# An attention recommender on one core: the dense part between residual and output, copies ahead of the relu, twins loaded in parts, later sums, store by GpSimd

## The chip, the cores and the metric

The kernel runs on one core of a Trainium2 chip. The metric is device time in microseconds (us) for one whole run over 16,384 examples. TensorE is called PE here, ScalarE ACT, VectorE DVE, GpSimd POOL and SyncE SP.

## The reference, cut to what matters

```python
emb = emb_tables[arange(26), sparse_idx]              # 26 rows of 64 per example
att = emb
for l in range(3):                                    # interacting layers, 2 heads of 32
    q, k, v = heads(att @ Wq[l]), heads(att @ Wk[l]), heads(att @ Wv[l])
    out = softmax(q @ k.T) @ v                        # 26 x 26 scores per example and head
    att = relu(join(out) + att @ Wres[l])
h = relu(concat(dense, emb.flat) @ dnn_W1 + dnn_b1)   # 13 + 1664 -> 256
h = relu(h @ dnn_W2 + dnn_b2)                         # 256 -> 128
y = sigmoid(relu(X @ lin_W + lin_b) + concat(att.flat, h) @ out_W)
```

All of it is fp32.

## The kernel before, in words

The batch is cut into 64 iterations of 256 examples. An iteration has 24 units: 3 layers (l) of 8 chunks (c) of 32 examples. The program of each engine is a list of slots, written out by hand. In slot s an engine does the work of several units at different stages: unit s+7 is projected to q and k (PROJ), unit s+5 gets its scores (SCORE), unit s+4 its softmax (PROB), unit s+1 its values (VALUE), and unit s its residual, output and relu. The hardware loop runs from slot 10 to slot 33, and slots 24 to 33 are called slots 0 to 9 of the next turn below. Each engine works strictly through its list; semaphores tie the lists together.

What an engine does in one slot, in this order:

- PE: projections into `qk_ps` (L362, L365); values into `v_ps` (L380); residual into `o_ps` (L394); output `o_ps` (L406), which needs `pt_bd` landed; scores `s_ps` (L420), which need `k_bd` landed and the subtraction of the scores before (`sub_done`), as `s_ps` has one bank. Then the dense part: in slots 10 to 16 the transposes of gathered rows (L435, two in slot 16, four in the others), in slots 17 to 23 and 0 to 6 two products each of the first dense layer (L456, L459), in slot 8 the second dense layer (L469) and the final sums (L480 to L487), nothing in slots 7 and 9. The projection of slots 1 to 16 reads `x`, which the relu of the slot before wrote; that of slots 17 to 23 and 0 reads `x0`.
- ACT: exp (L500), copy of q and k to `qk_sb` (L507), copy of v (L513), in slots 7 and 9 the relus of the dense part (L521, L529), relu of the output into `x` (L543), then in slots 10 to 16 the copies of the transposed embeddings to `by_field` and `x0` (L556, L557).
- DVE: row maximum (L591) and subtraction (L593) of unit s+5; row sum, reciprocal, product and 32x32 transposes (L600 to L610) of unit s+4; in slots 20 to 23 and 0 to 3 a sum over fields of `weighed` into `att_sb` (L619); in slot 9 the sigmoid (L624 to L629).
- SP: in even slots four DMAs that spread k into `k_bd` (L227) for two units at once, issued when `qk_sb` of the second is there, and behind them four that spread the probabilities into `pt_bd` (L239). The scores that need this `k_bd` are those of the next slot, the outputs that need this `pt_bd` those two slots on. In slots 15 and 17, four DMAs each that turn `by_field` into the "twins" `x_dnn` (L250: eight twins, L258: five). In slot 10 the indices of a later iteration, in slot 12 `x_den`, in slot 9 the store of `result` (L277), which waits for DVE, and `x_all`.
- POOL: for each iteration 52 indirect DMAs that gather the rows (L329), in seven groups, and among them `weigh(c)` (L304), the product of the attention output with its weights: c = 0 ahead of group 4, 1 and 2 ahead of group 5, 3 ahead of group 6, 4 to 7 behind. `weighed` has two buffers, so `weigh(c)` waits for DVE's sum of c-2. The gathers of an iteration begin when its indices have landed.

Of the kernel before, what the change touches and what calls it, by code (L numbers as in the profile page):

```python
# [31 lines left out]
TWINS = FIELDS // 2  # L32
EARLY_TWINS = 8
EARLY_SLOT, LATE_SLOT = 15, 17
PRODUCTS = 2 * (TWINS + 1)
# [3 lines left out]
H1_SLOT, L2_SLOT, H2_SLOT = 7, 8, 9  # L39
WEIGH, FINAL_SLOT, SIGMOID_SLOT = 4, 8, 9  # L40
TURN = 10
# [5 lines left out]
def interacting_attention_recommender(nc, table, idx, offs, xt, wq, wk, wv, wr, w1, b1, w2, b2,  # L47
# [8 lines left out]
    with ctx:  # L56
# [6 lines left out]
        def sem(name):  # L63
            return ctx.enter_context(nc.semaphore(name))
# [71 lines left out]
        x0_ready = sem("x0_ready")  # L136
        early_loaded = sem("early_loaded")
        late_loaded = sem("late_loaded")
        qk_done, qk_ready = sem("qk_done"), sem("qk_ready")
# [17 lines left out]
        denom_ready, result_ready = sem("denom_ready"), sem("result_ready")  # L157
        stored = sem("stored")

# [36 lines left out]
        def _(sp):  # L196
# [20 lines left out]
            def slot(it, s):  # L217
# [23 lines left out]

                i, there = turn(it, s, EARLY_SLOT, ahead=1)
                if there:
                    wait(sp, x0_ready, i * GROUPS + EARLY_TWINS // 2)
                    sp.sem_inc(sp_cleared, 1)
                    wait(sp, dnn_done, i)
                    sp.sem_inc(sp_cleared, 1)
                    for e, half in enumerate(halves):
                        for t in range(2):
                            sp.dma_start(x_dnn[halves[t], 0:EARLY_TWINS, e, :],  # L250
                                          by_field[half, t:2 * EARLY_TWINS:2, :]).then_inc(early_loaded, 16)
                i, there = turn(it, s, LATE_SLOT, ahead=1)
                if there:
                    wait(sp, x0_ready, (i + 1) * GROUPS)
                    sp.sem_inc(sp_cleared, 1)
                    for e, half in enumerate(halves):
                        for t in range(2):
                            sp.dma_start(x_dnn[halves[t], EARLY_TWINS:, e, :],  # L258
                                          by_field[half, 2 * EARLY_TWINS + t::2, :]).then_inc(late_loaded, 16)

# [13 lines left out]
                if there:  # L274
                    wait(sp, result_ready, i + 1)
                    sp.sem_inc(sp_cleared, 1)
                    sp.dma_start(out[i], result[:, :]).then_inc(stored, 16)  # L277
                    if not isinstance(i, int) or i + 1 < ITERATIONS:
                        wait(sp, final_done, i + 1)
                        sp.sem_inc(sp_cleared, 1)  # L280
                        sp.dma_start(x_all[:, :, :], xt[i + 1]).then_inc(x_all_loaded, 16)


            sp.sem_inc(stored, 16)
            over_slots(sp, slot)
            sp.wait_ge(idx_loaded, 16 * (ITERATIONS + 1))
            sp.wait_ge(stored, 16 * (ITERATIONS + 1))

        @block.gpsimd
        def _(pool):  # L290
# [19 lines left out]
            def gather(it, first, weighing):  # L310
# [8 lines left out]
                for g in range(GROUPS):  # L319
# [7 lines left out]
                    for f in range(FIELDS)[fields_of[g]]:  # L327
                        for e, half in enumerate(halves):
# [3 lines left out]
                            ).then_inc(gathered[g], 16)  # L332

            gather(0, True, False)
            gather(1, False, False)
            with pool.Fori(2, ITERATIONS) as it:
                gather(it, False, True)
                for c in range(4, CHUNKS):
                    weigh(it - 2, c)
            for it in range(ITERATIONS - 2, ITERATIONS):  # L340
                for c in range(CHUNKS):
                    weigh(it, c)

        @block.tensor
        def _(pe):
# [3 lines left out]
            def slot(it, s):  # L349
# [47 lines left out]

                i, u, n, there = unit(it, s)
                if there:
                    wait(pe, v_ready, n + 1)  # L400
                    wait(pe, pt_landed[u // 2 % 2], i * (UNITS // 4 * 64) + (u // 4 + 1) * 64)
                    for g in range(QUADS):
                        t, at = divmod(g, QUADS // SETS)
                        for b in range(BLOCKS):
                            e, h = divmod(b, HEADS)
                            last = pe.matmul(o_ps[quads[b ^ (t * HEADS)], t, at * QCOLS:(at + 1) * QCOLS],  # L406
                                             v_sb[u % VSLOTS][:, e, g, HD * h:HD * h + HD],
                                             pt_bd[u // 2 % 2][:, :, u % 2, g * BLOCKS + b, 0:FIELDS], start=False, stop=True,
                                             skip_group_check=True)
                    last.then_inc(o_done, 1)  # L410


                i, u, n, there = unit(it, s + SCORE)
                if there:
                    wait(pe, k_landed[u // 2 % 2], i * (UNITS // 4 * 64) + (u // 4 + 1) * 64)
                    wait(pe, sub_done, n)
                    for p in range(CHUNK):
                        g, a = divmod(p, 4)
                        queries = qk_sb[:, u % QSLOTS, :, :].rearrange("p k n -> p (k n)")[:, p * FIELDS:p * FIELDS + FP]
                        last = pe.matmul(s_ps[quads[a], 0, g * QCOLS:(g + 1) * QCOLS], queries,  # L420
                                         k_bd[u // 2 % 2][:, :, u % 2, p * FIELDS:(p + 1) * FIELDS], start=True, stop=True)
                    last.then_inc(s_done, 1)


                for g in range(GROUPS):
# [13 lines left out]
                for k in range(PRODUCTS // PER_SLOT):  # L439
                    at = DNN_SLOT + k  # L440
                    i, there = turn(it, s, at % UNITS, ahead=1 - at // UNITS)
                    if there:
                        if k == 0:
                            wait(pe, x0_ready, (i + 1) * GROUPS)
                            pe.wait_ge(dnn_w_loaded, DNN_LOADS)
                            wait(pe, early_loaded, (i + 1) * 64)
                            wait(pe, x_den_loaded, (i + 1) * 16)
                            wait(pe, h2_ready, i)
                        if k == EARLY_TWINS // PER_SLOT:
                            wait(pe, late_loaded, (i + 1) * 64)  # L450
                        for product in range(PER_SLOT * k, PER_SLOT * k + PER_SLOT):
# [21 lines left out]
                if there:  # L473
# [12 lines left out]
                    for e in range(2):  # L486
                        last = pe.matmul(lin_ps, lw_sb[:, e, :], x_all[:, e, :], start=e == 0, stop=e == 1)  # L487
                    last.then_inc(final_done, 1)

            over_slots(pe, slot)  # L490

        @block.scalar
        def _(act):
            act.wait_ge(buf_zeroed, 7)

            def slot(it, s):
# [35 lines left out]
                if there:  # L532
                    wait(act, final_done, i + 1)
                    act.activation(lin[:, :], td_ps[0:2, 0, 3 * PAIRS:4 * PAIRS], ACT.Relu, bias=lb_sb[:, 0:1]).then_inc(lin_ready, 1)

                i, u, n, there = unit(it, s)
                if there:
# [3 lines left out]
                    if l == 0 and not (isinstance(i, int) and i == 0):  # L541
                        wait(act, weighed_done, (i - 1) * CHUNKS + (c + 1))
                    act.activation(x[:, c, :, 0:FIELDS].rearrange("p (t n) f -> p t n f", t=SETS),  # L543
                                   o_ps[:, :, 0:SCOLS].rearrange("p t (n f) -> p t n f", f=FIELDS), ACT.Relu).then_inc(x_ready, 1)


                for g in range(GROUPS):
                    i, there = turn(it, s, EMBED_SLOT + g, ahead=1)
                    if there:
                        fields = fields_of[g]  # L550
                        wide = (fields.stop - fields.start) * PAIRS
                        wait(act, xt_done, i * GROUPS + (g + 1))
                        if g == 0:
                            wait(act, early_loaded, i * 64)
                            wait(act, late_loaded, i * 64)
                        act.activation(by_field[:, fields, :].rearrange("p f n -> p (f n)"), td_ps[:, 0, 0:wide], ACT.Copy)  # L556
                        act.activation(x0[:, :, :, fields].rearrange("p c n f -> p (c n) f"),  # L557
                                       td_ps[:, 0, 0:wide].rearrange("p (f n) -> p n f", n=PAIRS), ACT.Copy).then_inc(x0_ready, 1)

# [8 lines left out]
        def _(dve):  # L568
# [17 lines left out]
            def slot(it, s):  # L586
# [35 lines left out]
                if there:  # L622
                    wait(dve, lin_ready, i + 1)
                    dve.tensor_tensor(logit[:, :], td_ps[0:2, 0, 2 * PAIRS:3 * PAIRS], lin[:, :], ALU.add).then_inc(logit_ready, 1)  # L624
                    wait(dve, expneg_ready, i + 1)
                    dve.tensor_scalar(denom[:, :], expneg[:, :], 1.0, None, ALU.add).then_inc(denom_ready, 1)
                    wait(dve, denom_ready, i + 1)
                    wait(dve, stored, (i + 1) * 16)
                    dve.reciprocal(result[:, :], denom[:, :]).then_inc(result_ready, 1)  # L629
# [38 lines left out]
```

## Time and profile before

| | |
|---|---|
| time, median of 3 runs | 8321.69 us (8304.11 to 8333.36) |
| profiled execution: time, span | 8348.46 us, 8346.7 us |
| PE, DVE, ACT, POOL busy | 84%, 64%, 49%, 45% of the span |
| mean granted TensorE clock | 0.942 of full speed |
| DMA engines | 118 GB/s on average |
| one turn of the loop (24 slots) in the stretch shown below | 128.36 us |

A busy PE is not a PE at its peak, as matmuls are pipelined and their ends modelled. A pair is an even slot and the odd slot behind it, here measured from the end of the scores of the slot ahead of it to the end of the scores of its odd slot.

### The profile page before, as it was taken

The page shows a single profiled execution, that of the slowest core. Times are in us where ns is not written, and L with a number is a line of the kernel's source. Part 1 is how long each engine was busy: PE and PEld are TensorE (multiplying, and loading weights), DVE is VectorE, ACT ScalarE, POOL GpSimd, SP SyncE. Part 2 cuts the span into 40 slices and gives each one's busy share as a digit, 9 for nine tenths or more (in the row PEclk, how much of TensorE's full clock was granted, in tenths as well). Part 3 has the DMA queues.
Part 4 walks back from the last instruction along what each step waited for, and adds up shares of the span by engine and source line. Part 5 has one row for each costly group of instructions (what it writes and reads, how often), then busy time and mean ns, then how long its engine had stood idle before and what let it go on. Part 6 is the DMA issues. An engine that isn't in the chain of part 4 may idle for free.

```text
span 8346.7 us, 417934 instructions
## 1 busy us (share of the span) xinstructions
PE 6984.7 (84%) x178304; PEld 4832.2 (58%) x178304; DVE 5370.9 (64%) x9929; ACT 4112.3 (49%) x7361; POOL 3787.1 (45%) x3912
## 2 busy tenths in 40 slices
PE   5888888888888888888888888888888888888888
PEld 3555555555555555555555655555555555555555
DVE  4666666666666666666666666666666666666666
ACT  3455454454554545545445454454554544545444
POOL 6453443534535445344354453544534445344350
PEclk9999999999999999999999999999999999999999
DMA  4455554554545545455455554554545545555454
GB/s 104 112 126 116 118 123 111 122 118 117 122 111 124 121 110 127 114 120 121 112 122 118 117 122 111 123 121 110 126 111 118 122 113 123 121 115 124 110 123 102
DMA packets 741694, 981.27 MB, mean 118 GB/s; under 512 B 173609, under 2 KB 588598, under 8 KB 740150
## 3 DMA queue, kind: packets, MB, share of 16 engines
q1 hardware_dynamic: 633654, 846.79, 43.1%
q0 software_dynamic: 106496, 109.26, 6.5%
q8 instruction: 1534, 25.13, 1.4%
q14 instruction: 10, 0.08, 0.0%
HBM read 116.47 MB, written 0.07 MB: 14 GB/s over the span
## 4 chain that ended last, share of the span: by engine, by line
POOL 27%; PE 23%; issue 16%; SPq 14%; DMA 11%; ACT 4%; DVE 3%; POOLq 0%; ACTq 0%; DVEq 0%
POOL rows L329 24%; SPq L227 9%; DMA k_bd<-qk_sb 8%; PE s_ps L420 5%; PE qk_ps L362 4%; PE o_ps L406 4%; PE td_ps L456 4%; SPq L239 4%; POOL weighed L304 3%; DMA pt_bd<-pt_sb 3%; ACT qk_sb L507 3%; PE v_ps L380 2%; PE o_ps L394 1%; SPq L250 1%; PE td_ps L435 1%
## 5 line engine op out<-in xcount | busy, mean ns | idle before, releaser
L329 POOL DMA_INDIRECT rows<-in_table,idx_now x3328 | 3200.6, 962 | 1201.0 <-issue 943.7
L591 DVE TENSOR_REDUCE row_max<-s_ps 128x16 f32<-128x416 f32 x1536 | 905.1, 589 | 2241.4 <-PE s_ps L420 2177.5
L420 PE MATMUL s_ps<-k_bd,qk_sb 128*32 128x104 f32 x49152 | 1510.7, 263 | 767.5 <-DMA k_bd<-qk_sb 613.6
L500 ACT ACTIVATE e_sb<-e_sb 128x416 f32<-128x416 f32 x1536 | 846.0, 551 | 2410.7 <-DVE e_sb L593 2372.6
L420 PEld LDWEIGHTS s_ps<-k_bd,qk_sb 128*32 128x32 f32 x49152 | 1215.6, 113 | 906.8 <-DMA k_bd<-qk_sb 724.8
L362 PE MATMUL qk_ps<-x,w_k 64*64 64x416 f32 x6144 | 1491.2, 562 | 259.3 <-issue 148.7
L406 PE MATMUL o_ps<-pt_bd,v_sb 128*32 128x104 f32 x49152 | 1489.6, 260 | 163.4 <-DMA pt_bd<-pt_sb 113.2
L380 PEld LDWEIGHTS v_ps<-w_v,x 64*64 64x64 f32 x49152 | 1083.6, 141 | 757.6 <-issue 756.7
L406 PEld LDWEIGHTS o_ps<-pt_bd,v_sb 128*32 128x32 f32 x49152 | 1118.1, 111 | 682.1 <-issue 620.0
L365 PE MATMUL qk_ps<-x,w_q 64*64 64x416 f32 x6144 | 1490.8, 563 | 0.0
L507 ACT ACTIVATE qk_sb<-qk_ps 128x832 f32<-128x832 f32 x1536 | 1318.7, 859 | 329.2 <-PE qk_ps L365 296.6
L316 POOL TENSOR_TENSOR idx_now<-idx_in,offs_sb 128x52 int32<-128x52 int32 x64 | 23.6, 369 | 2946.4 <-DMA idx_in<-in_idx 2943.2
L610 DVE STREAM_TRANSPOSE pt_sb<-p_sb 128x512 f32<-128x512 f32 x1536 | 1092.8, 711 | 93.2
L380 PE MATMUL v_ps<-w_v,x 64*64 64x64 f32 x49152 | 1065.2, 224 | 99.0 <-issue 99.0
L543 ACT ACTIVATE x<-o_ps 128x416 f32<-128x416 f32 x1536 | 801.3, 522 | 623.0 <-PE o_ps L406 589.2
L456 PE MATMUL td_ps<-x_dnn,w_emb 128*128 128x256 f32 x3328 | 1036.5, 434 | 0.1
L605 DVE TENSOR_TENSOR p_sb<-e_sb,row_inv 128x416 f32<-128x416 f32 x1536 | 978.5, 637 | 58.8 <-DVE row_inv L602 0.3
L513 ACT ACTIVATE v_sb<-v_ps 128x512 f32<-128x512 f32 x1536 | 913.9, 595 | 78.6 <-PE v_ps L380 75.4
L593 DVE TENSOR_TENSOR e_sb<-s_ps,row_max 128x416 f32<-128x416 f32 x1536 | 908.0, 591 | 52.4
L600 DVE TENSOR_REDUCE row_sum<-e_sb 128x16 f32<-128x416 f32 x1536 | 882.5, 575 | 0.0
L394 PE MATMUL o_ps<-x,w_r 64*64 64x208 f32 x12288 | 878.8, 348 | 2.1 <-issue 1.1
L304 POOL TENSOR_TENSOR weighed<-x,ow_att_sb 128x416 f32<-128x416 f32 x512 | 562.1, 1098 | 404.3 <-ACT x L543 183.2
(42 smaller groups left out, 3909.5 us busy)
## 6 DMA issues: line engine op xcount, KB each, us to landing
pt_bd<-pt_sb SPq DMA_DIRECT2D x3072, 128.0 KB
k_bd<-qk_sb SPq DMA_DIRECT2D x3072, 104.0 KB
x_dnn<-by_field SPq DMA_DIRECT2D x256, 256.0 KB
rows<-in_table,idx_now POOLq DMA_INDIRECT x3328
x_dnn<-by_field SPq DMA_DIRECT2D x256, 160.0 KB
x_all<-in_xt SPq DMA_DIRECT2D x64, 39.0 KB
idx_in<-in_idx SPq DMA_DIRECT2D x65, 26.0 KB, 1.8
w_emb<-in_w SPq DMA_DIRECT2D x2, 832.0 KB
```

The costliest lines, as they stand in the source:

```text
L329: pool.indirect_dma_start(out=rows[:, f, half], out_offset=None, in_=table, in_offset=bass.IndirectOffsetOnAxis(ap=idx_now[:, 2 * f + e:2 ...
L362: pe.matmul(qk_ps[halves[1 - e], 1, 0:COLS], w_k[half, l, :], src[half, c, :, 0:FIELDS], start=True, stop=True)
L365: last = pe.matmul(qk_ps[half, 0, 0:COLS], w_q[half, l, :], src[half, c, :, 0:FIELDS], start=True, stop=True)
L380: last = pe.matmul(v_ps[halves[r], e, g * EMB:(g + 1) * EMB], src[half, c, 4 * g + 2 * r:4 * g + 2 * r + 2, :], w_v[half, l, :], start=Tru ...
L394: pe.matmul(o_ps[halves[e ^ t], t, 0:SCOLS], w_r[half, l, :], src[half, c, t * SET:(t + 1) * SET, 0:FIELDS], start=True, stop=False, skip_ ...
L406: last = pe.matmul(o_ps[quads[b ^ (t * HEADS)], t, at * QCOLS:(at + 1) * QCOLS], v_sb[u % VSLOTS][:, e, g, HD * h:HD * h + HD], pt_bd[u // ...
L420: last = pe.matmul(s_ps[quads[a], 0, g * QCOLS:(g + 1) * QCOLS], queries, k_bd[u // 2 % 2][:, :, u % 2, p * FIELDS:(p + 1) * FIELDS], star ...
L456: last = pe.matmul(into, w1_emb[:, t, hidden], x_dnn[:, t, :, :].rearrange("p e n -> p (e n)"), start=t == 0, stop=False)
L507: act.activation(qk_sb[:, u % QSLOTS, :, :], qk_ps[:, :, 0:COLS], ACT.Copy).then_inc(qk_ready, 1)
L513: act.activation(v_sb[u % VSLOTS][:, :, :, :].rearrange("p e g n -> p e (g n)"), v_ps[:, :, 0:QUADS * EMB], ACT.Copy).then_inc(v_ready, 1)
L605: dve.tensor_tensor(p_sb[:, :, 0:FIELDS], e[:, :, :], row_inv[:, :].unsqueeze(2).to_broadcast(wide), ALU.mult).then_inc(p_ready, 1)
L610: dve.transpose(pt_sb[u // 2 % 2][:, u % 2, :, :], p_sb[:, :, :]).then_inc(pt_done, 1)
```

## The change

Six edits. (1) PE: outputs and scores move from the place behind the residual to the end of the slot, so that the dense part stands between residual and output. (2) ACT: the copies to `by_field` and `x0` move ahead of the relu of their slot. (3) The twins are loaded in three parts (four, four and five twins) in slots 13, 15 and 17 with 19, instead of eight in slot 15 and five in slot 17; PE waits for a part ahead of its first product. (4) DVE's sums L619 come three slots later, in slots 23 and 0 to 6. (5) The store of `result` is issued by POOL ahead of its gathers and waited for behind them. (6) SP's wait for `result_ready` in slot 9 goes with it.

```diff
-EARLY_TWINS = 8
-EARLY_SLOT, LATE_SLOT = 15, 17
+TWIN_FROM = (0, 4, 8, TWINS)
+TWIN_SLOTS = ((13, 13, 13, 13), (15, 15, 15, 15), (17, 17, 19, 19))
-WEIGH, FINAL_SLOT, SIGMOID_SLOT = 4, 8, 9
+WEIGH, FINAL_SLOT, SIGMOID_SLOT = 7, 8, 9
...
 @block.sync
-                i, there = turn(it, s, EARLY_SLOT, ahead=1)
-                if there:
-                    wait(sp, x0_ready, i * GROUPS + EARLY_TWINS // 2)
-                    sp.sem_inc(sp_cleared, 1)
-                    wait(sp, dnn_done, i)
-                    sp.sem_inc(sp_cleared, 1)
-                    for e, half in enumerate(halves):
-                        for t in range(2):
-                            sp.dma_start(x_dnn[halves[t], 0:EARLY_TWINS, e, :],
-                                          by_field[half, t:2 * EARLY_TWINS:2, :]).then_inc(early_loaded, 16)
...
+                for k, slots in enumerate(TWIN_SLOTS):
+                    part = slice(TWIN_FROM[k], TWIN_FROM[k + 1])
+                    for d, at in enumerate(slots):
+                        i, there = turn(it, s, at, ahead=1)
+                        if there:
+                            e, t = divmod(d, 2)
+                            if d == 0:
+                                wait(sp, x0_ready, i * GROUPS + (part.stop + 1) // 2)
+                                sp.sem_inc(sp_cleared, 1)
+                                wait(sp, dnn_done, i)
+                                sp.sem_inc(sp_cleared, 1)
+                            sp.dma_start(x_dnn[halves[t], part, e, :],
+                                         by_field[halves[e], 2 * part.start + t:2 * part.stop:2, :]).then_inc(twin_loaded[k], 16)
...
-                    wait(sp, result_ready, i + 1)
-                    sp.sem_inc(sp_cleared, 1)
-                    sp.dma_start(out[i], result[:, :]).then_inc(stored, 16)
...
 @block.gpsimd
+            def store(it):
+                wait(pool, result_ready, it + 1)
+                pool.sem_inc(cleared, 1)
+                pool.dma_start(out[it], result[:, :]).then_inc(stored, 16)
+
+            def is_stored(it):
+                pool.wait_ge(stored, (it + 1) * 16)
+                pool.sem_inc(result_free, 1)
...
-            with pool.Fori(2, ITERATIONS) as it:
+            gather(2, False, True)
+            for c in range(4, CHUNKS):
+                weigh(0, c)
+            with pool.Fori(3, ITERATIONS) as it:
+                store(it - 3)
                 gather(it, False, True)
+                is_stored(it - 3)
                 for c in range(4, CHUNKS):
                     weigh(it - 2, c)
...
 @block.tensor     (the blocks of outputs L406 and scores L420 stand behind the dense part, word for word)
-                            wait(pe, early_loaded, (i + 1) * 64)
-                        if k == EARLY_TWINS // PER_SLOT:
-                            wait(pe, late_loaded, (i + 1) * 64)
+                        for part in range(3):
+                            if k == TWIN_FROM[part] // PER_SLOT:
+                                wait(pe, twin_loaded[part], (i + 1) * 64)
...
 @block.scalar     (the block of the relu L543 stands behind the copies L556 and L557, word for word)
-                            wait(act, early_loaded, i * 64)
-                            wait(act, late_loaded, i * 64)
+                            for k in range(3):
+                                wait(act, twin_loaded[k], i * 64)
...
 @block.vector
-                    wait(dve, stored, (i + 1) * 16)
+                    wait(dve, result_free, i + 1)
```

## Rows read from the trace of the kernel before

**Rows 1.** Waits of PE, whole span: who waits for what, us in total, times, longest.
```profile
PE s_ps L420 <- DMA k_bd<-qk_sb: 613.6, 404, 4.9
...
PE s_ps L420 <- DVE e_sb L593: 144.7, 83, 5.3
PE o_ps L406 <- DMA pt_bd<-pt_sb: 113.2, 174, 3.2
...
PE qk_ps L362 <- ACT x L543: 49.8, 135, 0.5
```

**Rows 2.** One loop turn in windows; pairs 10, 12, 14, 16, 18, 20+22, 0, 2, 4+6, 8.
```profile
core 0: us, PE busy (x) PEld busy (x) DVE busy (x) ACT busy (x) POOL busy (x), PEclk, DMA share, GB/s
6613.45:6627.33 13.88, 9.86 (x230) 6.99 (x230) 7.78 (x15) 6.01 (x12) 0.00 (x0) 0.75 0.28 62
6627.33:6636.90 9.57, 8.15 (x234) 5.83 (x234) 6.46 (x12) 6.67 (x13) 4.53 (x6) 1.00 0.51 130
6636.90:6645.85 8.95, 7.86 (x233) 5.58 (x234) 6.46 (x12) 6.45 (x12) 6.82 (x8) 1.00 0.50 124
6645.85:6660.43 14.58, 8.75 (x231) 6.08 (x231) 6.46 (x12) 6.37 (x12) 10.92 (x13) 0.88 0.85 190
6660.43:6671.30 10.87, 10.40 (x234) 6.78 (x233) 6.46 (x12) 4.85 (x8) 8.43 (x9) 0.85 0.64 141
6671.30:6690.28 18.98, 17.70 (x465) 12.33 (x465) 14.45 (x27) 9.64 (x16) 13.78 (x15) 1.00 0.50 129
6690.28:6701.03 10.75, 9.07 (x233) 6.07 (x233) 5.90 (x12) 3.34 (x6) 7.94 (x9) 1.00 0.54 129
6701.03:6714.15 13.12, 10.71 (x234) 6.93 (x233) 9.28 (x17) 5.68 (x11) 6.63 (x7) 0.87 0.30 65
6714.15:6731.55 17.40, 17.40 (x464) 12.09 (x464) 13.39 (x25) 10.13 (x18) 0.00 (x0) 1.00 0.51 111
6731.55:6741.81 10.26, 8.96 (x240) 6.35 (x240) 6.46 (x12) 5.27 (x11) 0.00 (x0) 1.00 0.53 116
```

**Rows 3.** Timeline of slot 6: start, duration, engine, line, operation, tiles, shape, idle before.
```profile
6722.82 0.59 DVE L591 TENSOR_REDUCE row_max<-s_ps 128x16 f32<-128x416 f32 x1 [0.85 <-PE s_ps L420]
...
6724.07 0.55 ACT L500 ACTIVATE e_sb<-e_sb 128x416 f32<-128x416 f32 x1 [1.35 <-DVE e_sb L593]
...
6724.74 0.86 ACT L507 ACTIVATE qk_sb<-qk_ps 128x832 f32<-128x832 f32 x1
...
6725.78 3.12 SPq L227 DMA_DIRECT2D k_bd<-qk_sb  x4
```

**Rows 4.** Timeline of SP's queue in slot 12.
```profile
6630.46 2.59 SPq L227 DMA_DIRECT2D k_bd<-qk_sb  x4
```

**Rows 5.** Timeline of SP's queue in slots 15 and 16, and of PE in slot 17.
```profile
6646.35 4.27 SPq L250 DMA_DIRECT2D x_dnn<-by_field  x4
6650.89 3.67 SPq L227 DMA_DIRECT2D k_bd<-qk_sb  x4
...
6658.82 1.62 PE L420 MATMUL s_ps<-k_bd,qk_sb 128*32 128x104 f32 x32 [4.03 <-DMA k_bd<-qk_sb]
```

**Rows 6.** Timeline of POOL and DVE: `weigh` of c = 2, 3 and 4, and the sum for c = 3.
```profile
6685.32 1.09 POOL L304 TENSOR_TENSOR weighed<-x,ow_att_sb 128x416 f32<-128x416 f32 x1 [0.48 <-POOL weighed L304]
...
6697.12 1.10 POOL L304 TENSOR_TENSOR weighed<-x,ow_att_sb 128x416 f32<-128x416 f32 x1
...
6703.93 1.09 POOL L304 TENSOR_TENSOR weighed<-x,ow_att_sb 128x416 f32<-128x416 f32 x1
...
6698.26 0.59 DVE L619 TENSOR_REDUCE att_sb<-weighed 128x16 f32<-128x416 f32 x1 [4.00 <-POOL weighed L304]
```

**Rows 7.** Timeline of PE and ACT: transposes of slot 10, copy of slot 12, dense product of slot 8.
```profile
6623.44 0.66 PE L435 MATMUL td_ps<-ident,rows 128*128 128x128 f32 x4
...
6627.96 0.60 ACT L556 ACTIVATE by_field<-td_ps 128x512 f32<-128x512 f32 x1 [0.53 <-PE td_ps L435]
...
6736.16 1.13 PE L469 MATMUL td_ps<-h,w_sb 128*128 128x256 f32 x4
```

More of the change, by code:

```diff
@@ L136, in interacting_attention_recommender @@
         x0_ready = sem("x0_ready")
-        early_loaded = sem("early_loaded")
-        late_loaded = sem("late_loaded")
+        twin_loaded = [sem(f"twin_loaded{k}") for k in range(3)]
         qk_done, qk_ready = sem("qk_done"), sem("qk_ready")
@@ L157, in interacting_attention_recommender @@
         denom_ready, result_ready = sem("denom_ready"), sem("result_ready")
-        stored = sem("stored")
+        stored, result_free = sem("stored"), sem("result_free")
         cleared, sp_cleared, pe_cleared = (sem(n) for n in ("cleared", "sp_cleared", "pe_cleared"))
@@ L239, in slot @@
                         sp.dma_start(pt_bd[pair][quad, a, :, :, :], pt_sb[pair][quad, :, :, :]).then_inc(pt_landed[pair], 16)
-                i, there = turn(it, s, EARLY_SLOT, ahead=1)
-                if there:
-                    wait(sp, x0_ready, i * GROUPS + EARLY_TWINS // 2)
-                    sp.sem_inc(sp_cleared, 1)
-                    wait(sp, dnn_done, i)
-                    sp.sem_inc(sp_cleared, 1)
-                    for e, half in enumerate(halves):
-                        for t in range(2):
-                            sp.dma_start(x_dnn[halves[t], 0:EARLY_TWINS, e, :],
-                                          by_field[half, t:2 * EARLY_TWINS:2, :]).then_inc(early_loaded, 16)
-                i, there = turn(it, s, LATE_SLOT, ahead=1)
-                if there:
-                    wait(sp, x0_ready, (i + 1) * GROUPS)
-                    sp.sem_inc(sp_cleared, 1)
[L256 to L259, printed above, removed]
+                for k, slots in enumerate(TWIN_SLOTS):
[11 more added lines that the diff above has]
+                                         by_field[halves[e], 2 * part.start + t:2 * part.stop:2, :]).then_inc(twin_loaded[k], 16)
                 i, there = turn(it, s, TURN, ahead=2)
@@ L274, in slot @@
                 if there:
-                    wait(sp, result_ready, i + 1)
-                    sp.sem_inc(sp_cleared, 1)
-                    sp.dma_start(out[i], result[:, :]).then_inc(stored, 16)
                     if not isinstance(i, int) or i + 1 < ITERATIONS:
@@ L281, in slot @@
                         sp.dma_start(x_all[:, :, :], xt[i + 1]).then_inc(x_all_loaded, 16)
-            sp.sem_inc(stored, 16)
             over_slots(sp, slot)
             sp.wait_ge(idx_loaded, 16 * (ITERATIONS + 1))
-            sp.wait_ge(stored, 16 * (ITERATIONS + 1))
         @block.gpsimd
@@ L332, in gather @@
                             ).then_inc(gathered[g], 16)
+            def store(it):
[5 more added lines that the diff above has]
+                pool.sem_inc(result_free, 1)
+            pool.sem_inc(result_free, 1)
             gather(0, True, False)
             gather(1, False, False)
-            with pool.Fori(2, ITERATIONS) as it:
+            gather(2, False, True)
[3 more added lines that the diff above has]
+                store(it - 3)
                 gather(it, False, True)
+                is_stored(it - 3)
                 for c in range(4, CHUNKS):
                     weigh(it - 2, c)
+            store(ITERATIONS - 3)
+            is_stored(ITERATIONS - 3)
             for it in range(ITERATIONS - 2, ITERATIONS):
@@ L342, in _ @@
                     weigh(it, c)
+                store(it)
+                is_stored(it)
         @block.tensor
@@ L395, in slot @@
                                       start=True, stop=False, skip_group_check=True)
[L398 to L422, printed above, removed]
                 for g in range(GROUPS):
@@ L488, in slot @@
                     last.then_inc(final_done, 1)
+                i, u, n, there = unit(it, s)
+                if there:
+                    wait(pe, v_ready, n + 1)
+                    wait(pe, pt_landed[u // 2 % 2], i * (UNITS // 4 * 64) + (u // 4 + 1) * 64)
+                    for g in range(QUADS):
+                        t, at = divmod(g, QUADS // SETS)
+                        for b in range(BLOCKS):
+                            e, h = divmod(b, HEADS)
+                            last = pe.matmul(o_ps[quads[b ^ (t * HEADS)], t, at * QCOLS:(at + 1) * QCOLS],
+                                             v_sb[u % VSLOTS][:, e, g, HD * h:HD * h + HD],
+                                             pt_bd[u // 2 % 2][:, :, u % 2, g * BLOCKS + b, 0:FIELDS], start=False, stop=True,
+                                             skip_group_check=True)
+                    last.then_inc(o_done, 1)
+                i, u, n, there = unit(it, s + SCORE)
+                if there:
+                    wait(pe, k_landed[u // 2 % 2], i * (UNITS // 4 * 64) + (u // 4 + 1) * 64)
+                    wait(pe, sub_done, n)
+                    for p in range(CHUNK):
+                        g, a = divmod(p, 4)
+                        queries = qk_sb[:, u % QSLOTS, :, :].rearrange("p k n -> p (k n)")[:, p * FIELDS:p * FIELDS + FP]
+                        last = pe.matmul(s_ps[quads[a], 0, g * QCOLS:(g + 1) * QCOLS], queries,
+                                         k_bd[u // 2 % 2][:, :, u % 2, p * FIELDS:(p + 1) * FIELDS], start=True, stop=True)
+                    last.then_inc(s_done, 1)
             over_slots(pe, slot)
@@ L534, in slot @@
                     act.activation(lin[:, :], td_ps[0:2, 0, 3 * PAIRS:4 * PAIRS], ACT.Relu, bias=lb_sb[:, 0:1]).then_inc(lin_ready, 1)
+                for g in range(GROUPS):
+                    i, there = turn(it, s, EMBED_SLOT + g, ahead=1)
+                    if there:
+                        fields = fields_of[g]
+                        wide = (fields.stop - fields.start) * PAIRS
+                        wait(act, xt_done, i * GROUPS + (g + 1))
+                        if g == 0:
+                            for k in range(3):
+                                wait(act, twin_loaded[k], i * 64)
+                        act.activation(by_field[:, fields, :].rearrange("p f n -> p (f n)"), td_ps[:, 0, 0:wide], ACT.Copy)
+                        act.activation(x0[:, :, :, fields].rearrange("p c n f -> p (c n) f"),
+                                       td_ps[:, 0, 0:wide].rearrange("p (f n) -> p n f", n=PAIRS), ACT.Copy).then_inc(x0_ready, 1)
                 i, u, n, there = unit(it, s)
@@ L544, in slot @@
                                    o_ps[:, :, 0:SCOLS].rearrange("p t (n f) -> p t n f", f=FIELDS), ACT.Relu).then_inc(x_ready, 1)
[L547 to L553, printed above, removed]
-                            wait(act, early_loaded, i * 64)
-                            wait(act, late_loaded, i * 64)
-                        act.activation(by_field[:, fields, :].rearrange("p f n -> p (f n)"), td_ps[:, 0, 0:wide], ACT.Copy)
-                        act.activation(x0[:, :, :, fields].rearrange("p c n f -> p (c n) f"),
-                                       td_ps[:, 0, 0:wide].rearrange("p (f n) -> p n f", n=PAIRS), ACT.Copy).then_inc(x0_ready, 1)
                 i, there = turn(it, s, SIGMOID_SLOT, ahead=-1)
```

## The prediction, as put on record

> **What bounds the kernel now.** I read the waits of PE first, then one turn of the loop in windows, then the timeline of each kind of pair. PE is busy 84% of the span, and what it waits for is above all `k_bd` ahead of the scores, then DVE's subtraction ahead of the scores, then `pt_bd` ahead of the outputs [rows 1]. The windows show where [rows 2]: pairs 4+6 run without any idle time of PE (17.40 busy of 17.40 us), pairs 20+22 lose 1.28 us, but pair 16 takes 14.58 us with 8.75 busy, pairs 0 and 2 lose 1.68 and 2.41 us, and behind each long stall the granted clock is under 1.00 (0.88 and 0.85 in pairs 16 and 18, 0.87 in pair 2, 0.75 in pair 10, where the loop turns round).
>
> Under these stalls lies one loop, which the reader should see in slot 6 [rows 3]. The scores of slot 5 end at 6722.75; then DVE's maximum (6722.82) and subtraction, ACT's exp (6724.07), and behind it on the same engine the copy of q and k (6724.74), then the first `k_bd` issue (6725.78): 3.03 us from scores to issue. In slot 12, where POOL gathers, the first issue is at 6630.46 and the scores that need it start at 6635.98 (the window's end less 0.92 us of scores), so issue to landing is 5.52 us [rows 2, 4]. A pair can't be shorter than 3.03 + 5.52 + 0.92 = 9.47 us with gathers beside it; the windows of pair 12 (9.57), pair 14 (8.95) and of pairs 20+22 (9.49 each) lie about there. Where POOL rests it can be shorter: pairs 4+6 take 8.70 each.
>
> **The change part by part.** The sum is made pair by pair against the turn of 128.36 us.
>
> *Dense part ahead of the outputs.* One would think that each wait for `k_bd` shrinks by a slot's dense work, about 1.1 us (four dense matmuls of slot 8 take 1.13 [rows 7]). It doesn't: between the ends of two pairs' scores PE has two slots of dense work, before the change and after it, only rotated, and the loop of 3.03 us starts at the end of the scores wherever the dense part stands. The copy of q and k stands behind exp on ACT, so an earlier projection doesn't help it. I book nothing for the floor of 9.47 us; bounds are minus 0.1 (the copy now waits for exp alone) and plus 0.1. In slot 8 the outputs wait 0.65 us for `pt_bd` (mean of the 174 waits [rows 1]); the second dense layer and the final sums now lie ahead of them and cover it. Pair 10 gets the transposes of slot 11 into its window beside those of slot 10, plus 0.66 us [rows 7]; its loop edge is untouched, and `k_bd` has slack there.
>
> *The relu loses its cover.* The next projection needs the relu of this slot in slots 1 to 16. Where PE has no dense work in between it waits 0.37 us (49.8 us over 135 times, two slots a turn [rows 1]). This now holds in slots 0 to 6 and 8 too. In pairs at the floor this wait lies inside the wait for `k_bd` and costs nothing; in pair 4 it costs 2 x 0.35, in pair 8 0.35, since nothing else is late there. Pair 6 had two dense parts in its window and now has one, so PE alone would need about 8.0 us (8.70 less 1.1 plus 0.35); the floor without gathers, at most 8.7, decides.
>
> *Copies ahead of the relu.* Two copies of 0.60 us [rows 7] in slots 10 to 15 now stand between the copy of v and the relu. ACT is busy 6.45 us in the two slots of pair 14 [rows 2], 3.2 each, and begins 1.3 us behind the scores (6724.07 less 6722.75 [rows 3]); with 0.3 to reach PE, the projection of the slot after starts 4.8 us behind them, and the next scores end 3.9 us (PE's 7.86 busy in pair 14, halved [rows 2]) behind a projection. Two slots thus take 4.8 + 3.9 = 8.7 us, under the floor of 9.47, so it is hidden by the wait for `k_bd`; if that cover is gone, 4.4 less 3.9 us in five slots, 2.5 us a turn. Slot 17 no longer waits for its last copy; that too goes into the floor.
>
> *Twins in parts.* In slot 15 SP issues four DMAs in 4.27 us, so `k_bd` of slot 16 is issued at 6650.89, 5.04 us behind the scores instead of 3.03, and takes 7.93 us to land instead of 5.52; PE idles 4.03 us and its clock halves for the scores (1.62 us) [rows 5]. The same number of DMAs with half the bytes now goes out in slot 13 and in slot 15, and two each of 160 KB in slots 17 and 19. Four issues of 128 KB lie between the 2.59 us of four `k_bd` and the 4.27 us; I take 3.5, so `k_bd` of slot 16 is 0.6 us late, and half of the added landing time, 0.6 to 1.2 us, of which 0.65 is booked. Pair 16: 9.47 + 0.6 + 0.65 = 10.7. Pair 14, where SP isn't blocked: 9.6. Pair 18, without the slow clock and the blocked queue: 9.5. Bounds for pair 16: 9.5 (no cost) and 14.58 (nothing gained). A rule that speaks against it is in the Trainium skill (DMA: Bandwidth & Descriptors, "Measured (HBM→SBUF...)"): batch DMAs to a MiB, since small ones run far under the peak. It would make 12 smaller DMAs dearer in total than 8. The same page's section "Why small descriptors are slow (HBM only)" exempts SBUF to SBUF, which these are. No row here shows either rule apart.
>
> *Sums three slots later, and POOL.* DVE now reaches L619 for c = 3 in slot 23 and waits 4.00 us for `weigh` of c = 3, which POOL runs behind eight gathers at 6697.12 [rows 6]; the scores of slot 1, then of slot 2, are late. The later place takes this away from pairs 0 and 2, but it makes a new wait: `weigh(2)` needs the sum of c = 0, which now comes at the end of slot 23. Queued behind it on POOL are the last 12 gathers and `weigh` 3 to 7. With the end of the scores of slot 23 as zero: DVE's six operations (3.23 busy, half of the 6.46 of two slots [rows 2], 3.4 with gaps) and the sum, 4.0; `weigh(3)` begins 11.8 us later (6685.32 to 6697.12), 15.8; `weigh(4)` 6.8 later, done at 23.7 [rows 6]. DVE comes to the sum of c = 4 at 18.6 + 3.4 = 22.0, waits 1.7, and takes the maximum of slot 4 1.0 us late; its subtraction is done at 25.5, and the scores of slot 5 don't start before 27. So the wait is hidden with 1.5 us to spare. Pairs 0 and 2: 9.3 each (the floor, less a little as POOL stands still for part of it). POOL's own delay costs nothing, as it is idle through pairs 4 to 10 (0.00 busy [rows 2]).
>
> *Store by POOL.* SP no longer waits in slot 9 for `result`, so the `k_bd` of slot 10 goes out 1 to 2 us earlier; its scores sit behind the loop edge and aren't waiting for it. Nothing booked; bounds minus 0.5 and plus 0.3.
>
> **Sum.** Pairs 10 to 8 in the order of the windows: 14.5, 9.5, 9.6, 10.7, 9.5, 18.8, 9.3, 9.3, 18.1 (4+6: 9.4 + 8.7), 10.0, together 119.3. To this 0.5 us for the waits for `pt_bd` that lie just at the edge: 119.8, minus 8.6 us a turn. Over 63 turns this is 540 us. The profiled execution took 8348 us, so 7808; the median of the runs is 27 us under it, so 7780.
>
> **The rivals.**
>
> A, the forecast: 7650 to 7900 us, chance 0.58.
>
> B, DVE's wait comes back three slots on. If `weigh(4)` ends more than 1.5 us later than worked out, each further us holds up the scores of slots 5 and 6. For it: POOL now waits for DVE and DVE for POOL. Against it: the margin. Pairs 0 and 2 lose 23.87 - 18.6 = 5.3 us today; coming back in two thirds that is 3.5 x 63 = 220: 8000 us. Chance 0.15.
>
> C, the relu and the copies aren't hidden: 2.5 for the copies and 2.5 for seven relus in pairs booked at the floor, 5.0 x 63 = 315: 8095 us. Against it: ACT is busy under 7 us of every pair [rows 2]. Chance 0.08.
>
> D, the other side: the cost of the twins goes by the number of DMAs and their place right ahead of a `k_bd`, not by bytes. The first four cost pair 16 14.58 - 9.5 = 5.1 us. Slots 13 and 15 would each pay that, slots 17 and 19 half, 15.3 us where pairs 16 and 18 lose 6.5 today. Less the 4.2 us of the other gains this is 4.6 us a turn slower, 8610 us. It decides from 3.6 us for each four DMAs on. For it: SP was blocked for 4.27 us by four issues [rows 5]; the Trainium skill's batching rule, above, points this way. Against it: 1 MB behind one another has to take its time on the engines (DMA share 0.85 in that window against 0.50 [rows 2]), which halves with the bytes. Chance 0.06.
>
> E, the floor falls too, since the landing time of 5.52 us shrinks towards the 4.75 (8.70 less 3.03 and 0.92) that pairs 4+6 bear out as transfers are spread: 0.5 us in seven pairs, 220 us: 7560. Chance 0.10.
>
> F, nothing to be measured, gains and losses cancelling: 0.03.
>
> **Range and chances.** 7620 to 8090 holds A and B and a part of C and E; the likeliest case's own range is 7650 to 7900. A measurement of this kernel tells 0.3% (25 us) from no change. Faster 0.91 (A, B, C, E), the same 0.03, slower 0.06.
>
> **What would show it.** In the new profile: waits of PE for DVE ahead of the scores near nothing; the wait in slot 17 under 1.5 us and no slow clock behind it; waits of the projection for the relu (L543) several times the 49.8 us, in slots 4 to 8 at least; waits for `k_bd` still there, 0.5 to 1 us a pair, as the dense part doesn't shorten them; POOL waiting about 6 us for DVE ahead of `weigh(2)`; every pair with gathers at 9.3 to 9.7 us. Wrong would be a pair at 12 or more outside the loop edge, or waits for `k_bd` gone.

## The result: 8322 to 7802 us, and the profile after

The median went from 8321.88 to 7802.2 us (7799.1 to 7825.11), ratio 0.9383, 95% interval 0.9359 to 0.9408. The forecast was 7780. The profiled execution took 7825.11 us with a span of 7823.4. The same turn in the same ten windows as [rows 2] (columns as there):

```profile
6785.59:6800.06 14.47, 10.80 (x232) 7.88 (x232) 7.84 (x16) 7.11 (x16) 0.58 (x1) 0.76 0.38 84
6800.06:6809.27 9.21, 8.24 (x232) 6.03 (x232) 6.47 (x12) 6.79 (x14) 6.13 (x8) 1.00 0.42 109
6809.27:6820.02 10.75, 8.00 (x236) 5.83 (x239) 6.47 (x12) 6.53 (x13) 8.31 (x9) 1.00 0.63 155
6820.02:6829.72 9.70, 9.69 (x235) 6.43 (x237) 6.46 (x12) 5.31 (x10) 7.26 (x9) 0.82 0.76 192
6829.72:6839.23 9.51, 8.81 (x237) 6.10 (x238) 6.46 (x12) 4.61 (x8) 7.38 (x8) 1.00 0.60 148
6839.23:6858.25 19.02, 17.65 (x469) 12.20 (x471) 14.54 (x24) 9.24 (x16) 11.94 (x13) 1.00 0.59 143
6858.25:6867.47 9.22, 8.75 (x233) 6.17 (x232) 7.40 (x14) 4.62 (x8) 3.56 (x4) 1.00 0.57 124
6867.47:6877.36 9.89, 9.25 (x237) 6.58 (x239) 7.78 (x14) 4.62 (x8) 7.20 (x8) 1.00 0.51 130
6877.36:6895.56 18.20, 16.55 (x460) 11.68 (x460) 14.87 (x28) 9.12 (x17) 7.19 (x7) 1.00 0.49 107
6895.56:6905.63 10.07, 8.96 (x241) 6.41 (x240) 6.68 (x13) 5.17 (x11) 0.00 (x0) 1.00 0.47 105
```

The turn takes 120.04 us instead of 128.36. Pair 16 gave 4.9 us, pair 18 1.4, pairs 0 and 2 together 4.8; pair 14 lost 1.8, pair 10 0.6 and pairs 4+6 0.8. Of the pairs outside the loop edge (pair 10) all but pairs 14, 6 and 8 now take 9.2 to 9.9 us (20 and 22 in the mean of the two, pair 4 9.92 and pair 6 8.28). The turn shown is a usual one: in the mean of 58 turns of this trace pair 14 takes 10.63 us, pair 16 9.88 and pair 4 10.17. PE's waits over the whole span answer to [rows 1]:

```profile
PE qk_ps L371 <- ACT x L566: 320.6, 619, 2.7
PE s_ps L495 <- DMA k_bd<-qk_sb: 226.1, 235, 4.0
...
PE o_ps L481 <- DMA pt_bd<-pt_sb: 79.7, 120, 2.6
```

The wait for DVE's subtraction (144.7 us) is gone. The wait for the relu (now L566) has grown from 49.8 to 320.6 us, that for `k_bd` has shrunk from 613.6 to 226.1, which is 0.3 us a pair (63 turns of 12 pairs).

### The profile page after: what moved, and what is told of

It is laid out like the page before. It is cut to its first block, busy times and chain, and to the rows that moved or that the text cites. A ratio compares the mean times of both kernels' runs of the same rounds, so it can differ in the third digit from the quotient of the medians.

```text
span 7823.4 us, 418599 instructions
## 1 busy us (share of the span) xinstructions
PE 6801.1 (87%) x178304; PEld 4799.9 (61%) x178304; DVE 5420.2 (69%) x9929; ACT 4048.8 (52%) x7361; POOL 3828.0 (49%) x3976
## 4 chain that ended last, share of the span: by engine, by line
PE 34%; SPq 16%; issue 13%; POOL 10%; DMA 9%; ACT 8%; DVE 8%; ACTq 0%; POOLq 0%; another core or an unknown queue 0%; DVEq 0%
SPq L227 9%; PE s_ps L495 8%; POOL rows L318 8%; PE o_ps L481 7%; PE qk_ps L371 6%; DMA k_bd<-qk_sb 5%; SPq L239 4%; ACT qk_sb L516 4%; PE v_ps L389 4%; PE td_ps L438 3%; DMA pt_bd<-pt_sb 3%; DVE row_max L600 3%; DVE e_sb L602 3%; SPq L253 3%; PE o_ps L403 3%
## 5 line engine op out<-in xcount | busy, mean ns | idle before, releaser
L371 PE MATMUL qk_ps<-x,w_k 64*64 64x416 f32 x6144 | 1444.0, 543 | 505.2 <-ACT x L566 320.6
L495 PE MATMUL s_ps<-k_bd,qk_sb 128*32 128x104 f32 x49152 | 1447.0, 257 | 236.6 <-DMA k_bd<-qk_sb 226.1
L481 PE MATMUL o_ps<-pt_bd,v_sb 128*32 128x104 f32 x49152 | 1462.9, 260 | 103.3 <-DMA pt_bd<-pt_sb 79.7
L389 PEld LDWEIGHTS v_ps<-w_v,x 64*64 64x64 f32 x49152 | 1112.9, 139 | 684.1 <-issue 676.3
L374 PE MATMUL qk_ps<-x,w_q 64*64 64x416 f32 x6144 | 1444.6, 547 | 0.0
L495 PEld LDWEIGHTS s_ps<-k_bd,qk_sb 128*32 128x32 f32 x49152 | 1184.6, 111 | 321.5 <-DMA k_bd<-qk_sb 298.1
L566 ACT ACTIVATE x<-o_ps 128x416 f32<-128x416 f32 x1536 | 802.5, 522 | 970.5 <-PE o_ps L481 846.2
L619 DVE STREAM_TRANSPOSE pt_sb<-p_sb 128x512 f32<-128x512 f32 x1536 | 1093.3, 712 | 93.2
L614 DVE TENSOR_TENSOR p_sb<-e_sb,row_inv 128x416 f32<-128x416 f32 x1536 | 1028.9, 670 | 58.8 <-DVE row_inv L611 0.3
L438 PE MATMUL td_ps<-x_dnn,w_emb 128*128 128x256 f32 x3328 | 962.9, 409 | 0.0
L403 PE MATMUL o_ps<-x,w_r 64*64 64x208 f32 x12288 | 917.3, 349 | 5.1 <-issue 3.9
L371 PEld LDWEIGHTS qk_ps<-x,w_k 64*64 64x64 f32 x6144 | 329.5, 133 | 791.6 <-issue 791.2
```

The lines of the kernel that those rows point to most:

```text
L371: pe.matmul(qk_ps[halves[1 - e], 1, 0:COLS], w_k[half, l, :], src[half, c, :, 0:FIELDS], start=True, stop=True)
L374: last = pe.matmul(qk_ps[half, 0, 0:COLS], w_q[half, l, :], src[half, c, :, 0:FIELDS], start=True, stop=True)
L389: last = pe.matmul(v_ps[halves[r], e, g * EMB:(g + 1) * EMB], src[half, c, 4 * g + 2 * r:4 * g + 2 * r + 2, :], w_v[half, l, :], start=Tru ...
L403: pe.matmul(o_ps[halves[e ^ t], t, 0:SCOLS], w_r[half, l, :], src[half, c, t * SET:(t + 1) * SET, 0:FIELDS], start=True, stop=False, skip_ ...
L438: last = pe.matmul(into, w1_emb[:, t, hidden], x_dnn[:, t, :, :].rearrange("p e n -> p (e n)"), start=t == 0, stop=False)
L619: dve.transpose(pt_sb[u // 2 % 2][:, u % 2, :, :], p_sb[:, :, :]).then_inc(pt_done, 1)
```

## The experiments

Each ran beside the kernel before, and ratios are against that. Line numbers shift by a few from kernel to kernel.

**1. The dense part alone** (edit 1 put into the kernel before).

> The kernel before with edit 1 alone (outputs and scores behind the dense part). Forecast's theory (the loop from scores over exp and the copy of q and k to k_bd doesn't depend on where the dense part stands): no gain, pair 10 longer by 0.6 us, pairs 4 and 8 by 0.35 to 0.7 for the relu, so 8320 to 8400 us. Rival (the dense part covers the wait for k_bd): about 1.1 us less in each of six or more pairs, 7.0 us a turn, 7900 us.

Measured: 8306.14 us, ratio 0.9972 (0.996 to 0.9985). Far from 7900, so the dense part does not shorten the turn; but a gain of 0.3% stands where none was forecast. PE's wait for `k_bd` does shrink, from 613.6 to 158.4 us, and other waits take its place: PE waits for the relu, and as the dense products now stand ahead of outputs and scores, it waits for the 1 MB of twins first.

```profile
PE qk_ps L362 <- ACT x L542: 244.5, 448, 1.5
PE td_ps L429 <- DMA x_dnn<-by_field: 207.7, 61, 5.4
...
PE s_ps L485 <- DMA k_bd<-qk_sb: 158.4, 225, 4.6
```

**2. The sums alone.**

```diff
-WEIGH, FINAL_SLOT, SIGMOID_SLOT = 4, 8, 9
+WEIGH, FINAL_SLOT, SIGMOID_SLOT = 7, 8, 9
```

> The kernel before with edit 4 alone (DVE's sums three slots later). Forecast's theory: pairs 0 and 2 fall from 23.9 to about 19 us and little else changes, 8030 to 8100 us. Rival (the wait only moves three slots on): within 0.5% of 8322. In the new kernel's trace ACT's relu of slot 4 waits for weigh of c = 4, which the forecast had missed; it should show here too, up to 1 us a turn in pair 4.

Measured: 8042.98 us, ratio 0.9667 (0.9636 to 0.9697), as expected. ACT's relu waits for `weigh` here too, 81.9 us in all against 1.1 in the kernel before:

```profile
ACT x L543 <- POOL weighed L304: 81.9, 65, 2.6
```

It costs PE little in the old order: its wait for this relu is 34.9 us in all, against 49.8.

**3. The twins alone** (edit 3 put into the kernel before).

> The kernel before with edit 3 alone (twins in three parts). Forecast's theory: pairs 16 and 18 fall from 25 to about 19.7 us, pair 14 rises by 1 us as the first k_bd of slot 14 stands behind the issues of slot 13: 4 us a turn, 8070 us (8020 to 8150). Rival (cost by the number of DMAs): slower than 8322, up to 8600.

Measured: 8312.35 us, ratio 0.9989 (0.9973 to 1.0006): nothing, against 8070 expected. The windows of one turn show why, here pair 16, pair 0 and pair 2:

```profile
6867.71:6877.73 10.02, 8.24 (x232) 5.76 (x231) 6.46 (x12) 6.48 (x12) 7.58 (x9) 1.00 0.70 176
...
6907.25:6921.32 14.07, 9.88 (x233) 6.78 (x233) 7.96 (x16) 5.09 (x11) 10.34 (x12) 0.93 0.36 91
6921.32:6934.16 12.84, 9.87 (x234) 6.71 (x233) 8.73 (x16) 4.86 (x10) 6.27 (x6) 0.94 0.30 65
```

Pair 16 fell from 14.58 to 10.02 us (10.7 were forecast), but pair 0 rose from 10.75 to 14.07. What waits there is DVE, and then PE for DVE; first the row of the kernel before, then that of this one, then PE's row of this one, to be read against 144.7 us in [rows 1]:

```profile
DVE att_sb L619 <- POOL weighed L304: 435.2, 147, 6.7
```
```profile
DVE att_sb L613 <- POOL weighed L298: 771.8, 192, 7.0
```
```profile
PE s_ps L414 <- DVE e_sb L587: 323.9, 145, 5.4
```

POOL's gathers run at their own pace, one each 1.25 us (0.95 busy, 0.30 idle), from the landing of the indices that slot 10 asks for. From there (`idx_now`) to `weigh(3)` it takes 66.96 us in the kernel before (6630.16 to 6697.12 [rows 6]) and 66.95 us here, though pair 16 is 4.6 us shorter:

```profile
6630.16 0.30 POOL L316 TENSOR_TENSOR idx_now<-idx_in,offs_sb 128x52 int32<-128x52 int32 x1 [48.70 <-DMA idx_in<-in_idx]
```
```profile
6849.77 0.29 POOL L310 TENSOR_TENSOR idx_now<-idx_in,offs_sb 128x52 int32<-128x52 int32 x1 [48.45 <-DMA idx_in<-in_idx]
...
6916.72 1.10 POOL L298 TENSOR_TENSOR weighed<-x,ow_att_sb 128x416 f32<-128x416 f32 x1
```

With the early sums DVE must meet `weigh(3)` and `weigh(4)` behind the gathers; whatever PE gains before that, it waits longer there.

**4. The new kernel with the sums put back** (WEIGH 4 again). It tests this coupling from the other side.

> The new kernel with edit 4 alone undone (sums in slots 20 to 23 and 0 to 3 again). Theory formed from the runs of one edit alone: with the early sums DVE waits for POOL's gathers, whose pace is fixed, so all that pairs 12 to 18 gain is given back in pairs 22, 0 and 2, and the time is near the kernel before, 8200 to 8320 us. Rival (gains add up pair by pair): sums alone were worth 280 us, so 8080 us.

Measured: 8255.15 us, ratio 0.9908 (0.9886 to 0.9931), as the coupling has it. DVE's wait for POOL is back:

```profile
DVE att_sb L628 <- POOL weighed L293: 758.6, 188, 6.8
```

Five of six edits together are worth 0.9% without the sums, and 6.2% with them.

**5. The new kernel with the dense part put back** (edit 1 undone alone).

> The new kernel with edit 1 undone (outputs and scores ahead of the dense part again), all else kept. Forecast's theory: 7720 to 7830 us, since the place of the dense part is worth nothing and the relu finds its cover again. Rival (dense part covers k_bd once the other stalls are gone): 8000 us or more.

Measured: 8446.12 us, ratio 1.0156 (1.0123 to 1.0189), slower than the kernel before, and far outside what the forecast's theory expected. The rival's "8000 us or more" was met, for another reason than it gave. PE's largest wait, and the end of slot 12 on PE and ACT:

```profile
PE qk_ps L371 <- ACT x L565: 719.1, 451, 2.6
```
```profile
2381.24 1.13 PE L415 MATMUL o_ps<-pt_bd,v_sb 128*32 128x104 f32 x32
...
2383.01 0.66 PE L443 MATMUL td_ps<-ident,rows 128*128 128x128 f32 x4
...
2384.21 0.60 ACT L554 ACTIVATE by_field<-td_ps 128x512 f32<-128x512 f32 x1 [2.93 <-PE td_ps L443]
2384.71 0.59 ACT L555 ACTIVATE x<-td_ps 128x512 f32<-128x512 f32 x1
2385.19 0.53 ACT L565 ACTIVATE x<-o_ps 128x416 f32<-128x416 f32 x1
...
2385.95 0.57 PE L371 MATMUL qk_ps<-x,w_k 64*64 64x416 f32 x2 [2.29 <-ACT x L565]
```

The relu needs the outputs, which end at 2382.37 (a modelled end), but it stands behind copies that wait for the transposes, and these now come last in the slot. Of the 2.93 us for which ACT is idle ahead of the first copy, the last 1.8 pass with the outputs done. The Trainium skill (TensorE: Matmul & The Clock Gate, "Architectural detail: the array is 16× 32×32, not 1× 128×128") calls ACT's queue strict FIFO. The trace agrees: the relu starts at 2385.19, behind both copies. Edit 1 undone alone is thus no measure of edit 1: edit 2 needs it.

**6. The new kernel with edits 1 and 2 both put back.** This takes edit 1 away without leaving the relu behind the copies.

> The new kernel with edits 1 and 2 undone together (outputs and scores ahead of the dense part, relu ahead of the copies), all else kept. Theory that the place of the dense part is worth nothing once the relu isn't queued behind the copies: pairs add up to 120.2 us a turn from the traces of the sums alone and the twins alone, 7740 to 7830 us. Rival (the dense part shortens pairs 12 and 18, as in the run with it alone, where pairs 10 to 18 lost 1.7 us): 7880 to 7950 us.

Measured: 7788.86 us (7780.27 to 7831.15), ratio 0.9365 (0.933 to 0.9401), the same as the new kernel. PE waits 380.6 us for `k_bd` here and 226.1 in the new kernel, but 35.3 instead of 320.6 us for the relu. What the two edits win in one pair they lose in others: in the mean of 58 or 59 turns of each trace the new kernel's pair 12 takes 9.18 us instead of 10.05 and pair 6 8.28 instead of 8.88, but pair 10 takes 14.45 instead of 13.66, pair 14 10.63 instead of 9.84 and pair 4 10.17 instead of 9.02.

```profile
PE s_ps L429 <- DMA k_bd<-qk_sb: 380.6, 377, 3.9
...
PE qk_ps L371 <- ACT x L552: 35.3, 83, 1.3
```

**7. The new kernel with the relu first** (edit 2 alone undone).

> The new kernel with edit 2 alone undone (relu ahead of the copies again). Forecast's theory: the copies ahead of the relu are hidden under the floor of k_bd, so 7780 to 7830 us. Rival: PE's waits for the relu in pairs 12 and 14 (1.8 us a turn in the new trace) are real time, so undoing gives 7700 us; a third reading is that copies behind the relu push exp and with it k_bd back, 7850 to 7900 us.

Measured: 7809.9 us, ratio 0.9388 (0.9354 to 0.9421). No difference: the copies ahead of the relu are hidden, as forecast.

**8. Sums and twins, nothing else** (edits 3 and 4 in the kernel before).

> The kernel before with edits 3 and 4 alone (twins in parts, sums later); the order on PE and ACT and the store by SP stay. Theory: these two make the whole gain, 7770 to 7820 us. Rival (the store by POOL matters, as SP's wait for result held up k_bd of slot 10 by 1.6 us): 7850 us or more.

Measured: 7821.01 us (7800.88 to 7859.29), ratio 0.9407 (0.9383 to 0.9431). It makes practically all of the gain; its interval meets that of the new kernel. From experiment 6 it differs by the store and SP's wait alone, 0.4% with overlapping intervals, so whether edits 5 and 6 are worth that stays open.

**9. Four buffers for `weighed`.** In the new kernel ACT has a wait that the forecast had not seen, first over the whole span, then in one turn, with PE behind it:

```profile
ACT x L566 <- POOL weighed L293: 107.4, 66, 3.1
```
```profile
6881.01 1.10 POOL L293 TENSOR_TENSOR weighed<-x,ow_att_sb 128x416 f32<-128x416 f32 x1
...
6882.14 0.52 ACT L566 ACTIVATE x<-o_ps 128x416 f32<-128x416 f32 x1 [1.67 <-POOL weighed L293]
...
6882.90 0.57 PE L371 MATMUL qk_ps<-x,w_k 64*64 64x416 f32 x2 [1.24 <-ACT x L566]
```

The relu of slot 4 overwrites the chunk of `x` that `weigh(4)` of the iteration before has to read. With four buffers POOL isn't stopped at `weigh(2)`:

```diff
-        weighed = [sb(f"weighed{i}", [PE_ROWS, CHUNK, FIELDS]) for i in range(2)]
+        weighed = [sb(f"weighed{i}", [PE_ROWS, CHUNK, FIELDS]) for i in range(4)]
...
-            dve.sem_inc(att_done, 2)
+            dve.sem_inc(att_done, 4)
```

with `weighed[c % 4]` and PE's final wait moved by 2 as well.

> The new kernel with four buffers of weighed instead of two, so that weigh(c) waits for the sum of c-4 and POOL isn't stopped at weigh(2). Theory: weigh(4) ends several us earlier, ACT's relu of slot 4 no longer waits for it (107 us in the new trace, 66 times), pair 4 falls by about 1 us: 7730 to 7770 us. Rival (POOL's stop gave the DMAs of pair 22 room, which is lost): no change, 7802.

Measured: 7760.3 us (7736.86 to 7801.07), ratio 0.933 (0.929 to 0.9371), which still meets the interval of the new kernel. ACT's wait falls from 107.4 to 9.0 us:

```profile
ACT x L566 <- POOL weighed L293: 9.0, 14, 0.8
```

**10. The twins three by three.** SP's queue in the new kernel, slots 13 to 16:

```profile
6809.99 3.56 SPq L253 DMA_DIRECT2D x_dnn<-by_field  x4
6813.84 2.60 SPq L227 DMA_DIRECT2D k_bd<-qk_sb  x4
...
6820.12 2.57 SPq L253 DMA_DIRECT2D x_dnn<-by_field  x4
6823.06 3.35 SPq L227 DMA_DIRECT2D k_bd<-qk_sb  x4
```

In slot 14 `k_bd` goes out 4.57 us behind the end of the scores (6809.27), in slot 16 3.04 us behind (6820.02).

```diff
-TWIN_SLOTS = ((13, 13, 13, 13), (15, 15, 15, 15), (17, 17, 19, 19))
+TWIN_SLOTS = ((13, 13, 13, 15), (15, 15, 17, 17), (17, 19, 19, 19))
```

> The new kernel with the twelve twin DMAs issued three each in slots 13, 15, 17 and 19 instead of four, four, two and two. Theory: k_bd of slot 14 is issued 1.1 us late in the new trace because four twin issues of slot 13 stand ahead of it; with three, pair 14 falls by 0.5 to 1 us and pairs 16 and 18 rise by less than 0.3: 7760 us (7740 to 7785). Rival (only moved): 7802.

Measured: 7774.16 us, ratio 0.9357 (0.934 to 0.9373): 0.3% in the expected direction, with intervals that just meet those of the new kernel.

**11. Both.**

> The new kernel with four buffers of weighed and the twins three each. Theory: both gains add, as nothing waits for POOL any more: 7710 to 7735 us. Rival (one takes the other's): 7760.

Measured: 7733.62 us (7711.81 to 7744.58), ratio 0.9291 (0.9275 to 0.9307), the fastest; its interval lies clear of the new kernel's. In SP's queue the three twins end 0.3 us ahead of a `k_bd` that goes out 3.50 us behind the scores (they end at 4937.15), instead of 4.57:

```profile
4938.33 2.04 SPq L253 DMA_DIRECT2D x_dnn<-by_field  x3
4940.65 2.61 SPq L227 DMA_DIRECT2D k_bd<-qk_sb  x4
```

**12. Both, in the old order of PE and ACT.**

> Four buffers and the twins three each, with the dense part behind the scores and the relu ahead of the copies as in the kernel before. Theory: in the old order the relu of slot 4 had cover and pair 4 took 9.0 us with two buffers, so only the twins help here: 7750 to 7780 us, 30 to 60 above the same in the new order. Rival (order is worth nothing at all): equal to it.

Measured: 7773.11 us (7757.59 to 7825.1), ratio 0.9363 (0.9334 to 0.9391). So with four buffers and the twins three each the new order is worth 0.5% (7773 against 7734; the intervals, 0.9334 to 0.9391 and 0.9275 to 0.9307, don't meet). Which of the two lets it count was not separated.

## Why the prediction was right, and where it was not

*The floor.* The loop from the end of the scores over DVE, exp, the copy of q and k and SP to the landing of `k_bd` was booked at 9.47 us, and pairs 12, 18, 20+22 and 0 took 9.2 to 9.5. The lengths came out. That this loop holds every such pair is not shown: in the turn shown PE waits for `k_bd` in pairs 14 and 18 alone, and over the whole span 235 times in 756 pairs, 0.3 us a pair where the forecast said 0.5 to 1.

```profile
6819.10 0.92 PE L495 MATMUL s_ps<-k_bd,qk_sb 128*32 128x104 f32 x32 [1.84 <-DMA k_bd<-qk_sb]
...
6838.31 0.92 PE L495 MATMUL s_ps<-k_bd,qk_sb 128*32 128x104 f32 x32 [0.70 <-DMA k_bd<-qk_sb]
```

Nor is 9.47 us the lower bound that the forecast takes it for: pair 14 of the kernel before took 8.95 us with gathers beside it.

*The dense part.* It was booked at nothing but small losses in pairs 10, 4 and 8, and in sum the order is worth little: nothing for edits 1 and 2 together (experiment 6), 0.3% for edit 1 alone (experiment 1), 0.5% for both in experiment 12. So the sum of PE's waits was no measure of the gain. Pair by pair the reasoning missed. In experiment 6 PE waits for `k_bd` in pair 12 in 58 of 59 turns, in the new kernel in 4 of 58, and the pair is 0.9 us shorter; it now waits for the relu there, 1.0 us in the mean. Why `k_bd` is no longer waited for in pair 12 was not tried. Pairs 10, 14 and 4 lose it again, of which pair 14 was not booked; that this cancels is luck.

*The sums.* Booked at 5.3 us in pairs 0 and 2, they gave 4.8 there. DVE's wait for `weigh(4)` is 1.34 us in that turn, against 1.7 booked, and PE never waits for DVE there, as said.

```profile
6882.14 0.59 DVE L628 TENSOR_REDUCE att_sb<-weighed 128x16 f32<-128x416 f32 x1 [1.34 <-POOL weighed L293]
```

The step that failed is what else waits for `weigh(4)`: the forecast followed DVE and not ACT's relu of slot 4, whose wait costs PE 1.24 us in pair 4. Pair 4 took 9.92 us against 9.4 booked. It did not show in the sum because pair 6 took 8.28 against 8.7. The forecast had 8.0 us there for PE alone and let the floor decide, at its upper bound of 8.7; it is PE that decides, 7.88 us busy and 0.4 of waits for the relu.

*The twins.* Pair 16 was booked at 10.7 with SP 0.6 us late, and pair 14 at 9.6 "where SP isn't blocked". It is the other way round: four issues in slot 13 took 3.56 us behind the load of `x_den`, and pair 14 took 10.75; those of slot 15 took 2.57 us, and pair 16 took 9.70. Two terms missed by 1.1 and 1.0 us and cancelled, which is luck. One sign failed too: no slow clock was forecast behind slot 15, but in the turn shown the granted clock of pair 16 is 0.82, and PE is busy for 9.69 of its 9.70 us. Rival D did not come: with twelve smaller DMAs pair 16 is 4.9 us shorter, and pair 14, which has four of them now, 1.8 us longer and not 5.1.

*The relu.* PE's waits for it grew as said, but they don't all lie inside the wait for `k_bd`: in pair 12 they are nearly all the waiting that there is, and in pair 8 0.97 us against 0.35 booked. Undoing the copies' place alone (experiment 7) changes nothing, so these copies are hidden as said.

*What the forecast had right only for all edits together.* It booked gains pair by pair, as if each could be had alone. Experiment 3 refutes that: before the sums moved, POOL's gathers set the time from slot 10 to slot 2, and a gain in pair 16 came back as a wait in pair 0. Against the kernel before in the same comparison (8328.9 and 8317.64 us) the sums alone gave 286 us, the twins alone 17 (an interval that holds no change), and both together 497. The forecast's "pairs 0 and 2 lose 5.3 us today" was true of a kernel with slow pair 16; with a fast one, as in experiment 3, they lose 8.3 (14.07 + 12.84 - 18.6).

*The wait at `weigh(2)`.* Said at about 6 us, 7.42 in the turn shown, and not free, as it is what makes `weigh(4)` late for the relu (experiment 9).

```profile
6862.34 1.09 POOL L293 TENSOR_TENSOR weighed<-x,ow_att_sb 128x416 f32<-128x416 f32 x1 [7.42 <-DVE att_sb L628]
```

## What to carry to other kernels

Find the loop of waits that bounds a stage and ask of each edit whether it shortens the loop or only turns it; the sum of an engine's waits is no measure of what can be gained. Then look in the new trace whether that loop is still the one waited for, as a right length doesn't show it. Where a second engine runs at its own pace (POOL here), saved time upstream comes back as a wait at the place where the two meet, so that place has to be loosened first, and an edit's worth can't be told by trying it alone. When a producer is made later, list every reader and every overwriter that waits for it, on all engines.

## What the runs showed that was not expected

Four twin issues of the same size on SP took 3.56 us in slot 13 and 2.57 in slot 15, where before four of twice the size took 4.27; what makes the first dearer was not tried. The granted clock in pair 16 is 0.82 even in the new turn shown, with PE waiting little in it, against 0.88 before; it is 1.00 in the pairs ahead and behind. What it follows was not separated here.
